# Scatter-adds of a routed expert layer wait for their neighbour only where the expert changes

## The edit

Scatters count in two semaphores by turns (two lanes). A scatter waits for the one two tiles earlier, and for its neighbour only where the tile's expert differs from the neighbour's: VectorE writes for each tile the count that it must wait for (`needed`) beside the tile list, and GpSimd reads it into a register. Tiles 1, 2 and 16 always wait for their neighbour. The spare rows are doubled, so that unfilled entries of two neighbouring tiles point at different rows. The distance from gather to scatter goes from 8 to 6 tiles.

```diff
+        AT = 12 * NT + 4 * REST * (NE - 1)
+        landed = row[:, AT:AT + 2 * (NT + 1)].bitcast(F32)
+        changes = row[:, AT + 2 * (NT + 1):AT + 4 * NT + 2].bitcast(F32)
+        needed = row[:, AT + 4 * NT + 2:AT + 6 * NT + 2].bitcast(I32)
...
-        nil = Ef[:, 1024:1024 + D]
+        nil = Ef[:, 1024:1024 + 2 * D].rearrange("p (a d) -> p a d", a=2)
...
-        s_add = sem("expert_output_added")
+        s_add = [sem(f"expert_output_added{i}") for i in range(2)]
...
-                sp.dma_start(out[TOKENS:TOKENS + P, :], nil).then_inc(s_zero, 16)
+                sp.dma_start(out[TOKENS:TOKENS + 2 * P, :].rearrange("(a p) d -> p a d", p=P), nil).then_inc(s_zero, 16)
...
-            sp.wait_ge(s_add, 16 * NT)
+            sp.wait_ge(s_add[0], 16 * ((NT + 1) // 2))
+            sp.wait_ge(s_add[1], 16 * (NT // 2))
...
+                step(nc.gpsimd.iota(landed.rearrange("p (n a) -> p n a", a=2), pattern=[[16, (NT + 1) // 2], [0, 2]], base=0,
+                                    channel_multiplier=0, allow_small_or_imprecise_dtypes=True))
...
             def scatter(i):
 
+                once = i in (1, 2, FIRST)
+                if i and not once:
+                    bound = pool.value_load(needed[0:1, i:i + 1], min_val=16, max_val=16 * NT)
                 pool.wait_ge(s_ysb, i + 1)
+                if i >= 2:
+                    pool.wait_ge(s_add[i % 2], 16 * (i // 2))
                 if i:
-                    pool.wait_ge(s_add, 16 * i)
+                    pool.wait_ge(s_add[(i - 1) % 2], 16 * ((i + 1) // 2) if once else bound)
                 pool.indirect_dma_start((out[0:KNOWN, :] if i < FIRST else out[:, :]), bass.IndirectOffsetOnAxis(filled[:, i, 0:1].bitcast(U32), 0),
-                                        ysb[:, i % NX, :], None, compute_op=ALU.add).then_inc(s_add, 16)
+                                        ysb[:, i % NX, :], None, compute_op=ALU.add).then_inc(s_add[i % 2], 16)
...
             pool.wait_ge(s_pv, B * SLOTS)
+            pool.wait_ge(s_tiles, 1)
...
-            LAG = NX + 4
+            LAG = NX + 2
             for i in range(NT + LAG):
                 if i == FIRST:
...
+                    pool.wait_ge(s_tiles, 2)
...
                 if i >= NX:
-                    act.wait_ge(s_add, 16 * (i - NX + 1))
+                    act.wait_ge(s_add[i % 2], 16 * ((i - NX) // 2 + 1))
...
                 step(nc.vector.reduce_sum(tile_f[:, 1, 0:n], times, AX_X))
+                step(nc.vector.tensor_tensor(changes[:, 1:n], tile_f[:, 0, 1:n], tile_f[:, 0, 0:n - 1], ALU.not_equal))
+                step(nc.vector.scalar_tensor_tensor(out=needed[:, lo + 1:hi], in0=changes[:, 1:n], scalar=16.0, in1=landed[:, lo:hi - 1],
+                                                    op0=ALU.mult, op1=ALU.add))
...
-                nc.vector.tensor_scalar(empty[:, :, 0], slot_no, P - 1, TOKENS, ALU.bitwise_and,
+                nc.vector.tensor_scalar(empty[:, :, 0], slot_no, 2 * P - 1, TOKENS, ALU.bitwise_and,
```

More of the change, by code:

```diff
@@ L139, in program @@
         slot_no = Ef[:, 512:512 + SPARE // P].bitcast(I32)
-        nil = Ef[:, 1024:1024 + D]
-        rows_d = nc.dram_tensor("rows_by_token", (TOKENS + P, D), F32, kind="Internal").ap()
+        nil = Ef[:, 1024:1024 + 2 * D].rearrange("p (a d) -> p a d", a=2)
+        rows_d = nc.dram_tensor("rows_by_token", (TOKENS + 2 * P, D), F32, kind="Internal").ap()
         slot_d = nc.dram_tensor("entry_by_slot", (SPARE, 2), I32, kind="Internal").ap()
@@ L405, in clear @@
                 sp.dma_start(slot_d.rearrange("(p n) a -> p n a", p=P), empty).then_inc(s_zero, 16)
-                sp.dma_start(rows_d[TOKENS:TOKENS + P, :], nil).then_inc(s_zero, 16)
-                sp.dma_start(out[TOKENS:TOKENS + P, :], nil).then_inc(s_zero, 16)
+                sp.dma_start(rows_d[TOKENS:TOKENS + 2 * P, :].rearrange("(a p) d -> p a d", p=P), nil).then_inc(s_zero, 16)
+                sp.dma_start(out[TOKENS:TOKENS + 2 * P, :].rearrange("(a p) d -> p a d", p=P), nil).then_inc(s_zero, 16)
             def store_base(b, g):
@@ L1272 @@
            for n in _NAMES]
-    out = nc.dram_tensor("out", (B * S + P, D), mb.dt.float32, kind="ExternalOutput").ap()
+    out = nc.dram_tensor("out", (B * S + 2 * P, D), mb.dt.float32, kind="ExternalOutput").ap()
     program(nc, *aps, out)
```

## The program it belongs to

```python
x = x + tanh(g_xattn[0]) * cross_attention(layernorm(x), ctx)

gate_logits = einsum('ble,en->bln', xn, gate_kernel)         # xn = layernorm(x)
top_k_weights, top_k_indices = top_k(gate_logits, 2)
weights = zeros_like(gate_logits).at[..., top_k_indices].set(softmax(top_k_weights))
layer_mult = silu(einsum('ble,neh->blnh', xn, w0)) * einsum('ble,neh->blnh', xn, w1)
intermediate = einsum('blnh,nhe->blne', layer_mult, wo)
x = x + tanh(g_ffn[0]) * einsum('blne,bln->ble', intermediate, weights)
```

## The kernel as it stood

| | before |
|---|---|
| time, median of 3 | 612.92 us |
| profiled execution | 615.65 us, span 612.8 us |
| busy PE, DVE, ACT, POOL | 80%, 63%, 43%, 37% of the span |
| chain that ended last, by engine | PE 44%, DMA 23%, DVE 19%, issue 6% |
| chain, its largest line | DMA out<-E,filled 17% |
| PE by 40 slices of 15.3 us (tenths) | 4668999899797789789477647889899999999800 |
| ACT waiting for DMA out<-E,filled, 410 to 613 us | 73.3 us, 24 times |

### One profiled run, no edit

The page is one execution under the profiler, slowest core; times in us unless marked ns, Lnnn a source line. Parts: engine busy times, 40 slices in busy tenths (PEclk is TensorE's granted clock), DMA queues, the critical chain, the costliest instruction groups (busy, mean ns, idle before and its releaser), DMA issues.

```text
span 612.8 us, 8963 instructions
## 1 busy us (share of the span) xinstructions
PE 492.6 (80%) x2730; PEld 244.0 (40%) x2730; DVE 387.5 (63%) x855; ACT 266.4 (43%) x325; POOL 225.1 (37%) x186
## 2 busy tenths in 40 slices
PE   4668999899797789789477647889899999999800
PEld 2312333334342234333133111466566666666500
DVE  6998788877677677779266800378665665665500
ACT  7206486856654747657365346243122222211200
POOL 7110423331124433034410522225545555455332
PEclk9857999999897899989697788799999999999965
DMA  8330223321232311331321060123443433334222
GB/s 257 110 102 22 68 63 94 104 87 45 85 111 65 77 35 53 112 96 36 85 70 37 1 36 3 57 90 39 37 50 54 62 62 52 52 53 64 32 26 26
DMA packets 34971, 39.95 MB, mean 65 GB/s; under 512 B 12624, under 2 KB 28560, under 8 KB 34928
## 3 DMA queue, kind: packets, MB, share of 16 engines
q0 software_dynamic: 12544, 24.95, 21.0%
q1 hardware_dynamic: 22384, 14.44, 8.6%
HBM read 23.25 MB, written 9.76 MB: 54 GB/s over the span
## 4 chain that ended last, share of the span: by engine, by line
PE 44%; DMA 23%; DVE 19%; issue 6%; SPq 4%; ACT 2%; POOLq 0%; DVEq 0%; ACTq 0%
DMA out<-E,filled 17%; PE PV L1144 8%; PE WB L1074 7%; PE SC L1130 6%; SPq L379 4%; DVE mx L936 4%; PE WB L1060 4%; DMA WE<-nat 3%; PE WB L1095 2%; PE SC L1029 2%; PE SC L1031 2%; PE SC L1030 2%; DMA WE<-small 2%; DVE nat L922 1%; PE WB L1067 1%
## 5 line engine op out<-in xcount | busy, mean ns | idle before, releaser
L936 DVE TENSOR_REDUCE mx<-WB 128x1 f32<-128x512 f32 x256 | 164.0, 683 | 39.3 <-PE WB L1074 38.3
L666 ACT ACTIVATE E<-SC 128x1024 f32<-128x1024 f32 x128 | 125.9, 1020 | 100.0 <-PE SC L1130 99.6
L1074 PE MATMUL WB<-KS,WE 128*128 128x512 f16 x256 | 102.3, 426 | 41.2 <-DVE mx L936 15.3
L505 POOL TENSOR_TENSOR WE<-stage,WE 128x1024 f16<-128x1024 f32 x24 | 51.0, 2125 | 189.1 <-ACT stage L628 169.1
L1130 PE MATMUL SC<-WE,KS 128*128 128x512 f16 x256 | 82.6, 411 | 10.6 <-DMA WE<-small 8.1
L571 POOL DMA_INDIRECT out<-E,filled x39 | 61.8, 1585 | 78.3 <-ACT E L697 59.7
L1074 PEld LDWEIGHTS WB<-KS,WE 128*128 128x128 f16 x256 | 23.7, 102 | 129.6 <-DVE mx L936 59.6
L1144 PE MATMUL PV<-E,V 128*17 128x512 f32 x512 | 72.6, 641 | 0.6 <-ACT E L666 0.6
L1029 PE MATMUL SC<-WE,nat 128*128 x156 | 60.2, 386 | 5.5 <-DVE nat L989 4.8
L1030 PE MATMUL SC<-WE,nat 128*128 x156 | 60.1, 386 | 0.0
L1031 PE MATMUL SC<-WE,nat 128*128 x156 | 60.1, 386 | 0.0
(11 more groups left out here) (146 smaller groups left out, 727.3 us busy)
## 6 DMA issues: line engine op xcount, KB each, us to landing
stage<-in_w POOLq DMA_DIRECT2D x16, 512.0 KB, 4.4
stage<-in_wo POOLq DMA_DIRECT2D x8, 512.0 KB, 4.3
KS<-nat SPq DMA_DIRECT2D x96, 32.0 KB, 2.1
WE<-nat SPq DMA_DIRECT2D x96, 32.0 KB, 2.2
c<-in_ctxT POOLq DMA_DIRECT2D x4, 512.0 KB, 4.3
out<-X SPq DMA_DIRECT2D x4, 512.0 KB, 3.1
rows_by_token<-xn SPq DMA_DIRECT2D x4, 512.0 KB, 2.8
X<-in_x SPq DMA_DIRECT2D x1, 1536.0 KB, 9.9
```

The costliest lines, as they stand in the source:

```text
L505: nc.gpsimd.tensor_tensor(WE[:, e, 2 * m + 1, :], part_stage(n), WE[:, e, 2 * m, :], ALU.subtract).then_inc(s_wsplit, 1)
L666: nc.scalar.activation(E[:, n % 4, :, :], SC[:, n % 2, :, :], ACT.Exp, scale=SCORE_SCALE).then_inc(s_exp, 1)
L936: last = nc.vector.reduce_max(mx[:, g % 2, tt, (j % 2) * 2 + j // 2:(j % 2) * 2 + j // 2 + 1], src, AX_X)
L1074: last = nc.tensor.matmul(dst, QS[:, pair, P * tt:P * (tt + 1)], KS[:, pair, r, :], start=True, stop=True)
```

## A guess before measuring

Serial scatters bounded the end; with waits skipped, TensorE at 4.55 us a tile should set it. 612.9 - 22 (earlier last scatter) + 0.7 (VectorE steps) is 591.6; predicted 592 us, range 586 to 601.

## Timing with the edit

Change in run time: -3.3%.

The changed kernel takes 592.43 us (median of 4 runs, 589.73 to 593.88) against 612.32 us for the kernel before (median of 4 runs, the three on its page and one more), a ratio of 0.967 (95% interval 0.963 to 0.972): about 20 us less. The profiled execution took 591.21 us with a span of 589.5 us. Of the four executions with the distance alone (first experiment), one, of 608.51 us, was in a slower state and is left out of its figures.

What follows compares the result with a forecast made beforehand.

Steps and rivals of the forecast that it cites:

- a serial chain that lags: Scatters, each awaiting the previous landing, run at 4.62 us against TensorE's 4.55 and end last from 477 us on.
- the full wait for roughly a third of the tiles: Scatters where the expert changes still wait for their neighbour, in roughly a third of the tiles.
- the last scatter at about 582.5 us: At the end, TensorE's last tile sets the last scatter's start: about 582.5 us instead of 604.63.
- took off 22: At the tail, the last scatter's earlier start makes the kernel 22 us shorter.
- The estimate was 3.3 us: GpSimd per tile: scatter 1.6 us, gather 1.0, 0.3 to 0.5 around each; some 3.3, below TensorE's 4.55.
- a register load without a price: On GpSimd, a register load for every tile comes on top of 3.3 us; no profile row shows its cost.
- the way to a slower kernel: On GpSimd, a register load over 2 us per tile would give about 617 us; chance of slower 0.03.
- the last batch's placements: Scatters lost time to these; a backlog of one or two scatters left could give the range's upper part, to 601 us.
- The two extra steps on VectorE: Two more steps of the tile list, before the second half of the tiles, give back about 0.7 us.

Runs made afterwards that it cites:

- first experiment: The kernel before with only the distance from gather to scatter cut from 8 to 6 tiles, every scatter still waiting: 602.44 us, ratio 0.982.

## Review

### Why the prediction was right

The forecast was 592 us, in a range of 586 to 601; the measured time is 592.43 us, against 612.32 us before.

**The main cause is that a scatter no longer waits for its neighbour within one expert.** With the changed kernel as it is, except that every scatter waits, the time was 607.8 us instead of 592.4; with the skipped waits alone, and the distance from gather to scatter 8 tiles as in the kernel before, it was 592.2 us. The scatters in series take 4.62 to 4.66 us each against 4.55 us a tile on TensorE, so what they lose they never get back; with the waits skipped they follow each other in 3.20 us and make it good within a few tiles. The forecast had this mechanism: a serial chain that lags, pushes back through the four output buffers, and is worked off once the wait is gone. ScalarE's waits for a scatter to free its buffer, 73.3 us before, are gone in the changed kernel. The forecast kept the full wait for roughly a third of the tiles; by the profile only four scatters were held by another's landing, 12.1 us in all.

**The size came from the tail, and it held, with a little luck in the last microseconds.** The forecast put the last scatter at about 582.5 us instead of 604.63, by letting TensorE finish its last tile without a held-back output buffer. It started at 581.42, and from there to the end of the span the changed kernel needs 8.1 us (589.5), as the kernel before did 8.2 (612.8). In the profiles the last scatter came 23.2 us earlier than before. Of these, 2.8 us came from attention ending earlier (first output copy at 402.05 against 404.88), with which the forecast had not reckoned. From first copy to last scatter the stage became 20.4 us shorter, 199.8 to 179.4, where the forecast took off 22. The medians of the executions differ by 19.9 us, where it had 21.3.

**GpSimd's own work was below TensorE's pace, as forecast.** The estimate was 3.3 us for a scatter and a gather with what lies between, plus a register load without a price. Two scatters with a gather between start 3.20 us apart (458.51 to 461.72), the pauses between them 0.30 us, as in the kernel before, which has no register load. So the load lengthens no pause there, and the way to a slower kernel, a load of over 2 us paid for each tile, did not come about.

**The backlog had two causes, and the forecast left the second part of the change without a price.** The backlog is the tiles whose output is copied and not yet scattered. The forecast said that the serial scatters were late because they start late and lose time to the last batch's placements, and it counted on the skipped waits to work this off. It gave no term to the shorter distance, by which they start two tiles sooner. With the distance alone the kernel took 602.4 us, 8 us less than the kernel before beside it (ratio 0.982, 0.974 to 0.990), so it does take away part of the backlog. The sum was still right, since the two gains do not add: with the waits skipped, distance 8 and distance 6 take the same time (592.2 and 592.4 us). With every scatter waiting and the rest of the change in place the gain was smaller, about 3 us (607.8 us); the 5 us between the two runs in series are not explained by their steps (4.66 and 4.62 us) and stay open.

**The two extra steps on VectorE behind the tile list were put at 0.7 us and take 0.41 us.** In VectorE's timeline of the changed kernel they stand at 425.80 and 426.01, and the next step of the tile list starts at 426.21:

```profile
425.80 0.17 DVE L859 TENSOR_TENSOR small<-small 1x22 f32<-1x22 f32 x1
426.01 0.17 DVE L860 SCALAR_TENSOR_TENSOR small<-small 1x22 int32<-1x22 f32 x1
426.21 0.17 DVE L862 CAST small<-small 1x23 int32<-1x23 f32 x1
```

TensorE's pause there is 2.96 us in this profile, 2.76 us in that of the kernel before and 2.55 us with the distance alone, which has no such steps either.

The Trainium skill ("Perfetto Trace Analysis", section "DMA Instruction — SWDGE (GPSIMD)") says that the profiled end of a DMA issued by GpSimd is the end of writing its descriptors, not of moving the data. The trace agrees that the engine's row ends before the data has landed: the scatter that starts at 549.27 is 1.59 us long on GpSimd, and its data has landed after 3.92 us. A kernel is planned by both numbers: 1.6 us is what the engine is held, 3.9 us what a dependent scatter waits.

### What to carry to other kernels

Where one engine issues transfers in series and each waits for the landing of the last, compare the serial step (landing and restart) with the pace of the engine that feeds it: 4.62 against 4.55 us looks like nothing, but a chain that is no faster than its feeder keeps every delay from earlier to the end. Ask which of the waits the data needs; a condition known only at run time can be put on chip as a number to wait for, and here reading it left the pauses between GpSimd's transfers at 0.30 us and, in two profiles with all scatters in series, went with a step of 4.66 instead of 4.62 us. Before pricing several parts of a change apart, ask whether they remove the same backlog: here the shorter distance gives 8 us alone, the skipped waits 18, and both together 20, so they do not add.

### What the runs showed of the hardware

**TensorE's granted clock fell behind a pause of 2.55 us and did not fall behind one of 2.76 us.** The rows are the windows from 430 to 440 us: behind the window and its length stand the busy times of the five engines, then the granted clock as a share of 2.4 GHz, the DMA share and GB/s. The kernel before has a clock of 1.00:

```profile
430.00:440.00 10.00, 8.89 (x58) 5.94 (x59) 6.78 (x14) 1.67 (x3) 5.83 (x6) 1.00 0.52 47
```

The changed kernel has 0.89:

```profile
430.00:440.00 10.00, 10.00 (x60) 6.24 (x59) 5.21 (x10) 2.14 (x4) 5.47 (x6) 0.89 0.39 47
```

The kernel before with the distance alone has 0.83:

```profile
430.00:440.00 10.00, 10.00 (x55) 5.95 (x54) 5.18 (x11) 1.67 (x3) 5.79 (x6) 0.83 0.48 33
```

A mean below 1 is a stay at the lower level, 1.2 GHz. The pauses ahead were 2.76 us (before, no fall), 2.96 us (changed) and 2.55 us (distance alone). In TensorE's timeline of the changed kernel the matmuls behind the pause are 0.63 us long at the lower level and 0.38 us at the full one:

```profile
428.19 0.39 PE L1046 MATMUL SC<-WE,nat 128*128 x1 [2.96 <-DVE nat L1006]
...
429.29 0.63 PE L1047 MATMUL SC<-WE,nat 128*128 x1
...
432.26 0.38 PE L1048 MATMUL SC<-WE,nat 128*128 x1
```

From the restart to the transposes it took 4.29 us (428.19 to 432.48) against 2.60 us in the kernel before (431.11 to 433.71): 1.7 us, which the changed kernel lost beside its gain. What decides whether the clock falls was not tried.

**Scatters among the placements of the last batch took longer to land than the others, up to 2.3 times the median, in both kernels.** In the changed kernel those issued at 426.63, 435.39, 441.17 and 446.92 landed after 7.4, 4.5, 9.1 and 7.6 us, in the kernel before those at 426.14, 433.58 and 441.21 after 6.4, 6.9 and 6.6 us; the median of all scatters is 3.9 and 3.8 us. The last of the four, in the chain of waits of the changed kernel:

```profile
446.92 7.59 DMA out<-E,filled
```

GpSimd then waited 5.47 us for it, and the skipped waits made this harmless: by 480.94 it waits for ScalarE's copies again. Why the landings are late was not tried.
